# A flamingo block's prologue in chunks of 512 tokens, with the first key differences and twelve scales on GpSimd

### What does this kernel compute?

```python
Q = jnp.einsum('bsm,hmd->bhsd', _layernorm(x), Wq)      # 16 heads of 64
K = jnp.einsum('bsm,hmd->bhsd', ctx, Wk)                # ctx: 1601 x 256
V = jnp.einsum('bsm,hmd->bhsd', ctx, Wv)
scores = jnp.einsum('bhsd,bhtd->bhst', Q, K) / jnp.sqrt(jnp.asarray(64, Q.dtype))
O = jnp.einsum('bhst,bhtd->bhsd', jax.nn.softmax(scores), V)
x = x + jnp.tanh(g_xattn[0]) * (transpose(O) @ Wo)
# then x + tanh(g_ffn[0]) * ffn(_layernorm(x)), not touched by the change
```

### What does the change do?

The prologue is put in another order. The statistics, the deviation and the scales of the first four token tiles come first; the other tiles' statistics stand among Q0's steps, and their twelve scales are on GpSimd. The transposes of chunks 1 to 3 (10 to 15) come after units 3, 7 and 10, in the bank pair that the units of the prologue gave up: these now alternate between two bank pairs (SHALLOW) instead of three. The first pair's key differences are made by GpSimd from the copies in SBUF, in three steps each, with `psum_p` as scratch; ScalarE makes the high part of the keys from PSUM and then the copy. GpSimd's high half of the context stands first in its list, and its low half last. T0 comes after two of the four early units.

```diff
@@ -60,7 +60,9 @@
 OUT3 = ["D3'", "Oa3'", "Ob3'"]
 PREP = [f"{k}{n}" for k in "KQV" for n in range(4)]
 BEFORE_M = ["K0", "K1", "K2", "K3", "Q0"]
-WITHIN_M = {2: "Q1", 6: "V0", 10: "V1", 14: "V2"}
+WITHIN_M = {6: "Q1", 9: "V0", 12: "V1", 14: "V2"}
+TURNED_WITHIN = {3: 10, 7: 12, 10: 14}
+SHALLOW = 2
 PROLOGUE = BEFORE_M + [WITHIN_M[n] for n in sorted(WITHIN_M)] + ["T0"]
 D_AT, OA_AT, OB_AT, T_AT = (2, 14), (6, 18), (8, 20), (9, 21)
 PREP_AT = {0: "V3+", 7: "V0", 10: "K0", 12: "K1", 19: "V1", 22: "K2", 24: "K3",
@@ -265,6 +267,7 @@
         desk_full, desk_free = sem("desk_full"), sem("desk_free")
         hi_ready, zeroed = sem("hi_ready"), sem("zeroed")
         head_zero, k_copied, k_apart, d_ready = sem("head_zero"), sem("k_copied"), sem("k_apart"), sem("d_ready")
+        first_d = sem("first_d")
         max_full, max_free, nm_ready = sem("max_full"), sem("max_free"), sem("nm_ready")
         sc_full, exp_done, pv_done = sem("sc_full"), sem("exp_done"), sem("pv_done")
         added, den_inv = sem("added"), sem("den_inv")
@@ -302,6 +305,10 @@
                 src = [((xn if n < 16 else xn2)[:, 4 * c + j, kt * P:(kt + 1) * P], P) for j in range(4)]
                 return (src, xn_ready, 4 * c + 4) if n < 16 else (src, xq_ready[c % 2], c // 2 + 1)
 
+        def turn_bank(n):
+
+            return quad[2 + n % 2] if 10 <= n < 16 else quad[n % 4]
+
         def weights_from(n):
 
             if n < 8:
@@ -467,12 +474,36 @@
                             weights_low(k, p + 1)
                     add(p, i)
 
+            def first_differences(n):
+
+                c0, w = k_cols(n)
+                cols, d = slice(c0, c0 + w), psum_p[:, 0, 0:w]
+                pool.wait_ge(desk_free, n + 1)
+                if n:
+                    pool.wait_ge(first_d, 3 * n)
+                nc.gpsimd.tensor_tensor(d, k_all[:, APART + c0:APART + c0 + w], k_all[:, cols], ALU.subtract)\
+                  .then_inc(first_d, 1)
+                pool.wait_ge(first_d, 3 * n + 1)
+                nc.gpsimd.tensor_copy(d_hi[0][:, cols], d).then_inc(first_d, 1)
+                pool.wait_ge(first_d, 3 * n + 2)
+                nc.gpsimd.tensor_tensor(d_lo[0][:, cols], d, d_hi[0][:, cols].bitcast(F32), ALU.subtract)\
+                  .then_inc(first_d, 1)
+
             pool.wait_ge(zeroed, 4)
-            weights_low("Q", 0)
+            pool.wait_ge(head_zero, 1)
             pool.wait_ge(took_act, 4)
             pool.wait_ge(took_dve, 4)
             for kt in range(KT):
                 nc.gpsimd.tensor_copy(ctx_hi[:, kt, :], ctxT[:, kt, :]).then_inc(ctx_high, 1)
+            weights_low("Q", 0)
+            first_differences(0)
+            first_differences(1)
+            pool.wait_ge(rs_ready, 2)
+            for j in range(4, TOK):
+                nc.gpsimd.tensor_scalar(xn[:, j, :], xacc[:, j, :], mv[:, j, 0:1], rs[:, j:j + 1],
+                                        ALU.subtract, ALU.mult).then_inc(xn_ready, 1)
+            first_differences(2)
+            first_differences(3)
             for kt in range(KT):
                 pool.wait_ge(ctx_high, kt + 1)
                 nc.gpsimd.tensor_tensor(ctx_lo[:, kt, :], ctxT[:, kt, :], ctx_hi[:, kt, :].bitcast(F32),
@@ -498,9 +529,10 @@
         def _(act):
             def take_turned(n, dst, cols, extra=None):
                 act.wait_ge(turned, n + 1)
-                last = nc.scalar.activation(dst, quad[n % 4][:, 0:cols], ACT.Copy)
+                bank = turn_bank(n)
+                last = nc.scalar.activation(dst, bank[:, 0:cols], ACT.Copy)
                 if extra is not None:
-                    last = nc.scalar.activation(extra, quad[n % 4][:, cols - 1:cols], ACT.Copy)
+                    last = nc.scalar.activation(extra, bank[:, cols - 1:cols], ACT.Copy)
                 last.then_inc(took_act, 1)
 
             def desk_piece(p, name, b):
@@ -521,9 +553,13 @@
                     c0, w = k_cols(n)
                     copied = k_all[:, APART + c0:APART + c0 + w]
                     act.wait_ge(desk_full, desk_before(p, name) + 1)
-                    nc.scalar.activation(copied, bank[:, 0:w], ACT.Copy).then_inc(k_copied, 1)
-                    act.wait_ge(k_copied, q * 4 + (n + 1))
-                    nc.scalar.activation(k_hi[to][:, c0:c0 + w], copied, ACT.Copy).then_inc(hi_ready, 1)
+                    if prologue:
+                        nc.scalar.activation(k_hi[to][:, c0:c0 + w], bank[:, 0:w], ACT.Copy).then_inc(hi_ready, 1)
+                        nc.scalar.activation(copied, bank[:, 0:w], ACT.Copy).then_inc(desk_free, 1)
+                    else:
+                        nc.scalar.activation(copied, bank[:, 0:w], ACT.Copy).then_inc(k_copied, 1)
+                        act.wait_ge(k_copied, q * 4 + (n - 3))
+                        nc.scalar.activation(k_hi[to][:, c0:c0 + w], copied, ACT.Copy).then_inc(hi_ready, 1)
                 if k == "W":
                     dst, w = weights_to(int(name[1:]))
                     act.wait_ge(desk_full, desk_before(p, name) + 1)
@@ -556,22 +592,30 @@
             nc.scalar.activation(sd[:, 0:1], epst[:, :], ACT.Sqrt).then_inc(table_in, 1)
             for n in range(0, 8, 2):
                 take_turned(n, *turned_to(n))
-            for name in PROLOGUE:
-                if name == "K1":
-                    weights_high("Q", 0)
-                if name == "K2":
-                    act.wait_ge(stats, TOK)
-                    act.wait_ge(table_in, 1)
-                    nc.scalar.activation(sd[:, :], mv[:, :, 1], ACT.Sqrt, bias=epst[:, :]).then_inc(sd_ready, 1)
-                    act.wait_ge(g_in, 32)
-                    nc.scalar.activation(tg[:, :], gates[:, :], ACT.Tanh).then_inc(tg_ready, 1)
-                if name == "Q0":
-                    for n in (8, 9):
-                        take_turned(n, *turned_to(n))
+            def deviations(tiles, so_far):
+
+                act.wait_ge(stats, so_far)
+                nc.scalar.activation(sd[:, tiles], mv[:, tiles, 1], ACT.Sqrt, bias=epst[:, :]).then_inc(sd_ready, 1)
+
+            act.wait_ge(table_in, 1)
+            desk_piece(-1, "K0", 0)
+            deviations(slice(0, 4), 4)
+            weights_high("Q", 0)
+            for name in ("K1", "K2", "K3"):
                 desk_piece(-1, name, 0)
-                if name == "Q0":
-                    for n in range(10, 16):
-                        take_turned(n, *turned_to(n))
+            for n in (8, 9):
+                take_turned(n, *turned_to(n))
+            desk_piece(-1, "Q0", 0)
+            deviations(slice(4, TOK), TOK)
+            for n in range(UNITS):
+                if n in TURNED_WITHIN:
+                    for m in (TURNED_WITHIN[n], TURNED_WITHIN[n] + 1):
+                        take_turned(m, *turned_to(m))
+                if n in WITHIN_M:
+                    desk_piece(-1, WITHIN_M[n], 0)
+            act.wait_ge(g_in, 32)
+            nc.scalar.activation(tg[:, :], gates[:, :], ACT.Tanh).then_inc(tg_ready, 1)
+            desk_piece(-1, "T0", 0)
 
             def exp(p, i):
                 rows = key_tile(i % TT)
@@ -698,7 +742,7 @@
 
             def unit_max(g, n, deep):
 
-                bank = mpair[(g * UNITS + n) % 3] if deep else mpair[0]
+                bank = mpair[(g * UNITS + n) % SHALLOW] if deep else mpair[0]
                 j, u = n // 4, n % 4
                 if n == 0 and not (isinstance(g, int) and g == 0):
                     dve.wait_ge(nm_ready, g)
@@ -724,14 +768,12 @@
                 if k == "K":
 
                     c0, w = k_cols(n)
-                    if isinstance(p, int) and p == -1 and n == 0:
-                        dve.wait_ge(head_zero, 1)
-                    dve.wait_ge(k_copied, q * 4 + (n + 1))
+                    dve.wait_ge(k_copied, q * 4 + (n - 3))
                     nc.vector.tensor_tensor(bank[:, 0:w], bank[:, 0:w], k_all[:, c0:c0 + w], ALU.subtract)\
                       .then_inc(k_apart, 1)
-                    dve.wait_ge(k_apart, q * 4 + (n + 1))
+                    dve.wait_ge(k_apart, q * 4 + (n - 3))
                     nc.vector.tensor_copy(d_hi[to][:, c0:c0 + w], bank[:, 0:w]).then_inc(d_ready, 1)
-                    dve.wait_ge(d_ready, q * 4 + (n + 1))
+                    dve.wait_ge(d_ready, q * 4 + (n - 3))
                     nc.vector.tensor_tensor(d_lo[to][:, c0:c0 + w], bank[:, 0:w],
                                             d_hi[to][:, c0:c0 + w].bitcast(F32), ALU.subtract).then_inc(desk_free, 1)
                 if k == "O":
@@ -804,35 +846,33 @@
                 kt, c = n % 2, n % 8 // 2
                 cols = slice(c * CHUNK, (c + 1) * CHUNK)
                 dve.wait_ge(took_act, n - 3)
-                nc.vector.tensor_tensor(xn_lo[:, kt, cols], quad[n % 4], xn_hi[:, kt, cols].bitcast(F32),
+                nc.vector.tensor_tensor(xn_lo[:, kt, cols], turn_bank(n), xn_hi[:, kt, cols].bitcast(F32),
                                         ALU.subtract).then_inc(took_dve, 1)
 
```

(62 more changed lines are left out.)

### What did one profiled run look like?

One profiled execution on the slowest core, in us unless ns is written; L12 is line 12 of the kernel. 1 busy time (PEld: TensorE's weight loads), 2 busy tenths in 40 slices (PEclk: granted clock), 3 DMA queues, 4 the chain that ended last, 5 costly groups with the idle time before them and its releaser, 6 DMA issues.

```text
span 1427.6 us, 20433 instructions
## 1 busy us (share of the span) xinstructions
PE 1287.2 (90%) x7146; PEld 712.4 (50%) x7146; DVE 968.3 (68%) x1279; ACT 606.7 (42%) x739; POOL 952.1 (67%) x426
## 2 busy tenths in 40 slices
PE   4799999999999999999999999999998889599238
PEld 3555545554555455545554555455544334277127
DVE  6756667666766667667766667666767885758982
ACT  3244444444444344444444344444443334247730
POOL 3078787878787778788778677887787787302100
PEclk8899999999999999999999999999999999699669
DMA  4000000000000000000000000000001000000001
GB/s 120 5 8 1 1 3 14 1 1 4 14 1 1 3 16 1 1 1 15 1 1 2 17 1 1 1 16 1 1 1 49 1 1 1 22 1 1 0 0 59
DMA packets 24437, 13.91 MB, mean 10 GB/s; under 512 B 13962, under 2 KB 24076, under 8 KB 24332
## 3 DMA queue, kind: packets, MB, share of 16 engines
q1 hardware_dynamic: 24332, 12.53, 3.1%
HBM read 10.29 MB, written 2.10 MB: 9 GB/s over the span
## 4 chain that ended last, share of the span: by engine, by line
PE 63%; DVE 30%; issue 3%; ACT 2%; POOL 1%; DMA 0%; DVEq 0%; SPq 0%; POOLq 0%
PE scores L1020 19%; PE desk L1020 17%; PE ob L1020 15%; DVE mx L706 11%; PE mb L1020 11%; DVE desk L758 8%; DVE lanes L894 1%; POOL psum_p L454 1%; PE scores L1037 1%; DVE o_sb L761 1%; DVE xacc L742 1%; DVE gate L992 1%; ACT up L665 1%; DVE gate L965 1%; DVE st L686 1%
## 5 line engine op out<-in xcount | busy, mean ns | idle before, releaser
L454 POOL TENSOR_TENSOR psum_p<-psum_p,ring 128x1024 f32<-128x1024 f32 (+1 forms) x352 | 838.2, 2381 | 144.3 <-ACT ring L583 109.4
L706 DVE TENSOR_REDUCE mx<-mb 128x2 f32<-128x800 f32 x499 | 495.4, 993 | 296.1 <-PE mb L1020 296.1
L583 ACT ACTIVATE ring<-scores 128x1024 f32<-128x1024 f32 (+1 forms) x416 | 404.1, 1022 | 392.9 <-PE scores L1020 392.9
L1020 PE MATMUL ob<-ring,v_pair 128*64 128x512 f32 (+1 forms) x1664 | 406.2, 607 | 0.3 <-ACT o_sb L594 0.3
L1020 PE MATMUL mb<-k_hi,q_hi 64*128 64x400 f32 x998 | 215.4, 428 | 39.0 <-DVE mx L706 22.8
L1020 PEld LDWEIGHTS mb<-k_hi,q_hi 64*128 64x128 f32 x998 | 94.3, 185 | 262.2 <-DVE mx L706 156.6
L1020 PEld LDWEIGHTS ob<-ring,v_pair 128*64 128x64 f32 (+1 forms) x1664 | 103.2, 136 | 176.6 <-issue 139.4
L1020 PE MATMUL scores<-q_hi,d_hi 64*128 64x512 f32 (+1 forms) x832 | 167.1, 397 | 0.0
L1020 PE MATMUL scores<-q_hi,d_lo 64*128 64x512 f32 (+1 forms) x832 | 166.1, 394 | 0.0
L1020 PE MATMUL scores<-q_lo,d_hi 64*128 64x512 f32 (+1 forms) x832 | 165.9, 394 | 0.0
L450 POOL TENSOR_TENSOR psum_p<-ring 128x1024 f32<-128x1024 f32 x32 | 75.8, 2369 | 131.7 <-ACT ring L583 104.8
(11 more groups left out here) (186 smaller groups left out, 1168.5 us busy)
## 6 DMA issues: line engine op xcount, KB each, us to landing
xacc<-in_x SPq DMA_DIRECT2D x4, 512.0 KB, 6.2
out<-xacc SPq DMA_DIRECT2D x4, 512.0 KB, 2.9
v_pair<-in_ctx SPq DMA_DIRECT2D x2, 768.0 KB
w_k<-in_L_xattn_Wk SPq DMA_DIRECT2D x16, 64.0 KB, 2.0
w_q<-in_L_xattn_Wq SPq DMA_DIRECT2D x16, 64.0 KB, 2.0
w_v<-in_L_xattn_Wv SPq DMA_DIRECT2D x16, 64.0 KB, 2.1
w_o<-in_L_xattn_Wo SPq DMA_DIRECT2D x8, 128.0 KB, 2.1
shift<-nmT SPq DMA_DIRECT2D x64, 2.0 KB
```

The lines of the kernel that those rows point to most:

```text
L454: nc.gpsimd.tensor_tensor(acc, acc, ring[0:rows, i % RING, :], ALU.add).then_inc(added, 1)
L583: nc.scalar.activation(ring[0:rows, i % RING, :], sc[i % 2][0:rows, :], ACT.Exp, scale=SCALE)\
L706: nc.vector.tensor_reduce(mx[:, :, j, u], bank[:, :, 0:MPIECES[u][1]], AX.X, ALU.max)\
L1020: return nc.tensor.matmul(out_, lhsT, rhs, start=start, stop=stop, skip_group_check=onto)
```

### How long did it take before?

| | |
|---|---|
| median of 3 runs | 1427.71 us (1427.52 to 1428.52) |
| profiled execution: time, span | 1429.4 us, 1427.6 us |
| mean granted TensorE clock | 0.953 of full speed |
| busy: PE, DVE, ACT, POOL | 90%, 68%, 42%, 67% of the span |
| chain that ended last | PE 63%, DVE 30%, issue 3%, ACT 2%, POOL 1% |

### What happened to the run time?

Run time stayed within half a per cent, down by 0.38%.

The kernel after takes 1423.69 us (median of 10 runs, 1419.11 to 1425.2), the kernel before, run with it, 1426.93 us. The ratio is 0.9962, 95% interval [0.9949, 0.9975]: about 5.4 us faster. The two medians by themselves differ by less, 3.2 us; the ten runs of either kernel spread over 6 to 8 us. The profiled execution of after took 1424.48 us with a span of 1422.7 us, 4.9 us less than before's 1427.6 us.

The account below looks back on a forecast made before the run. VectorE's chain bounds the first window's start (63.3 us): first maximum at 25 to 29 us, plus 23 us work and 7 us waits, ends maxima at 55 to 59, 4 to 8 earlier; forecast 1421.5 us, 8 in 10 between 1415.5 and 1426.5.

Parts of the forecast that it names:

- The window's start: End of the prologue's maxima on VectorE: forecast at 55 to 59 us, 4 to 8 us earlier than before.
- an earlier start move the end by as much: Chunks' windows behind the first: they follow in a fixed order, so an earlier start moves the end equally.
- the first maximum at 25 to 29 us: VectorE in the prologue: first maximum forecast to start between 25 and 29 us, not at 41.
- 23 us of VectorE's work: Behind the first maximum: 20 maxima of 0.92 us, six lower halves of 0.6, second query's lower half, small pieces.
- 7 us of waits: VectorE's waits behind the first maximum: two-bank products and the wait for GpSimd's first scales, 7 us by estimate.
- The four held scales: VectorE's first four scales: begun near 16 us, under GpSimd's new differences, they may again take up to 5 us.
- GpSimd's new differences in this place: GpSimd near 16 us: its new key differences were expected to run while VectorE made the first four scales.
- From the end of these scales to the first query: Prologue, first four scales' end to first query: 7.0 us, as in the kernel before (27.91 to 34.91).
- the second reciprocal and GpSimd's first scales: Transposes after the fourth unit: they wait for both of these, about 2 us.
- each query or value product between the units: Prologue with two banks for three: each product of 2 to 3.3 us leaves VectorE idle about a microsecond.
- GpSimd's list: GpSimd in the prologue: its list, with 7.1 us for the context's low half, ends by about 47 us, before its first addition.

### Why was the prediction right, and where its steps were wrong?

**The main cause.** The kernel is faster because VectorE, which sets when the first window starts, lost two burdens: its key differences, about 6.8 us, and 3.7 us in which its scales stood held, that is, were kept waiting inside their own duration, behind GpSimd. The window starts when the 20th row maximum of the prologue ends, at 63.15 us before and 57.07 us after. It is not the new order that brought this. In the old order, with the differences on GpSimd, all 16 scales on VectorE and GpSimd's context low half and differences made to wait for those scales, the 20th maximum ended at 53.77 us, 9.4 us earlier than before and 3.3 us earlier than in the changed kernel. With the low half made to wait (and the small low part of the query's weights put behind the context's high half) and nothing else, it ended at 59.52 us, 3.6 us earlier than before.

Two pairs give the price of the new order. With the differences on GpSimd, all scales on VectorE and none of them held, the 20th maximum ended at 56.06 us in the new order, with its two banks, and at 53.77 us in the old: the order and its banks together cost 2.3 us. Which of the two costs it was not tried. With the differences on VectorE and again no scale held, it ended at 61.14 us in the new order with GpSimd's twelve scales and at 59.52 us in the old with all scales on VectorE: all of this together costs 1.6 us. GpSimd's twelve scales were a poor bargain too: with them back on VectorE, in the changed kernel, it ended 1.0 us earlier (56.06 against 57.07 us), though the times of these two kernels can't be told apart. Each of these figures is from one traced execution. Counted from the first layernorm statistic, whose start differed by up to 1.2 us between the traces, the three prices are 2.7, 2.3 and 0.9 us: they keep their sign.

**Faster, and by how much.** The forecast was 1421.5 us, 6.2 us less than 1427.71; the measured median is 1423.69 us, and the measured ratio, 0.9962, is 5.4 us. The window's start was to come 4 to 8 us earlier and came 6.1 us earlier. The prediction let an earlier start move the end by as much. For a third of the kernel it did: the negated maxima of the chunks between 90 and 483 us began 6.3 to 6.7 us earlier than before. Behind that the lead moved with TensorE's granted clock: it was 7.4 us at 1100 us and 9.9 us at 1142 us, where in between the kernel before had stretches of 5 us at 0.73 and 0.79 and the kernel after none, and 6.6 us at the last chunk (1172.37 against 1178.97 us), where the kernel after had stretches at 0.69, 0.63 and 0.66 and the kernel before none. That this is near 6.1 us again is luck. In the old order with GpSimd out of the way the lead was 9.5 us at 483 us and 14.7 us at the last chunk.

**Where the sum came from.** The prediction put the first maximum at 25 to 29 us and added 23 us of VectorE's work and 7 us of waits. Measured were 25.00 us, 23.0 us and 9.0 us, so the sum was right in its work and 2 us short in its waits, and the earliest start of the range made up for them. What it did not ask is whether the early start is worth having. The first maximum began 16.3 us earlier than before, but six lower halves and their transposes, which stood ahead of the maxima before, stood between them now, and new waits with them: 10.2 of the 16.3 us were gone at the last maximum. In the old order with GpSimd out of the way the first maximum began at 32.70 us, 7.7 us later than in the changed kernel, and the 20th ended 3.3 us earlier.

**The four held scales.** The prediction said that a scale takes 1.27 us while GpSimd makes the context's low half, and that the first four, begun near 16 us, might again take up to 5 us. The 1.27 was an average over four. One of before's scales took 3.64 us, as long as the GpSimd instruction beside it, and the median one 0.40. VectorE and GpSimd of the kernel before:

```profile
23.61 3.64 DVE L819 TENSOR_SCALAR ring<-xacc,mv,rs 128x256 f32<-128x256 f32 x1
...
23.50 3.61 POOL L478 TENSOR_TENSOR ctx_lo<-ctxT,ctx_hi 128x1602 fp32r<-128x1602 f32 x1
```

After the change four scales took 1.38 us, from 14.86 to 16.24 us, because GpSimd was idle from 14.96 to 16.82 us, waiting for the high part of the query's weights, which ScalarE made when their load had landed. The prediction had GpSimd's new differences in this place, and they came later, from 17.51 us; so the four short scales were luck. An earlier load could have closed the gap; this wasn't tried. From the end of these scales to the first query took 8.1 us (to 24.36 us), where 7.0 were forecast. What a hold costs where there is no gap was seen when the differences were put on GpSimd in the old order and nothing made GpSimd wait: eight scales took 14.25 us, where they take 2.67 us unheld, and the 20th maximum ended at 67.17 us, 4.0 us later than before.

**The waits.** The prediction put them at 7 us by estimate: about 2 us for the second reciprocal and GpSimd's first scales, and about a microsecond for each query or value product between the units. There are four of these products, so its terms make 6 us, not 7. The total is near the 9.0 us measured, from terms that missed either way. The wait for the scales was mis-sized most: it was 5.92 us, since one takes GpSimd 1.23 us. With a copy of the same size, 0.35 us each, which leaves out the normalisation of twelve tiles, it fell to 2.44 us and the 20th maximum ended 3.4 us earlier, at 53.69 us. The products cost 1.86 us behind the second query, nothing behind the first two value products, 1.11 us behind the third. The second query's six products took 2.93 us at TensorE's lower clock level, 0.50 (1.2 GHz); the first two rows are the kernel after, the third the run with copies (length, busy us of PE, PEld, DVE, ACT, POOL, then the granted clock, DMA share, GB/s):

```profile
30.00:35.00 5.00, 2.93 (x12) 2.07 (x12) 0.33 (x1) 1.19 (x2) 5.00 (x5) 0.50 0.00 0
35.00:40.00 5.00, 3.79 (x10) 2.35 (x10) 3.66 (x5) 0.12 (x1) 5.00 (x5) 0.50 0.00 0
...
30.00:35.00 5.00, 3.75 (x13) 2.18 (x13) 3.71 (x5) 1.00 (x2) 4.71 (x8) 0.50 0.00 0
```

TensorE's idle time of 4.65 us for GpSimd's scales is not needed for the low clock there: with copies this idle time was 0.92 us, and the same six products took 2.93 us again.

**GpSimd's list.** It was to end by about 47 us and ended at 53.17 us, 6 us late, as its twelve scales alone took 14.50 us. This cost nothing: its first addition began at 62.52 us.

**The 1.2 us between 6.1 and 4.9.** The profiled execution gained 4.9 us, from a start 6.1 us earlier. Near 1184 us TensorE idled for 2.26 us, as it did before the change, but here the granted clock then fell. Stretches of the kernel after (start and end, length, busy us of PE, PEld, DVE, ACT, POOL, then the granted clock, DMA share, GB/s):

```profile
1182.00:1184.00 2.00, 0.09 (x2) 0.00 (x0) 2.00 (x7) 1.15 (x2) 1.86 (x2) 1.00 0.00 0
1184.00:1186.00 2.00, 1.66 (x6) 0.74 (x7) 0.48 (x2) 0.49 (x1) 1.53 (x1) 0.61 0.00 0
1186.00:1188.00 2.00, 2.00 (x8) 0.48 (x4) 0.28 (x1) 0.00 (x0) 0.00 (x0) 0.54 0.00 0
```

Eight value products took 3.28 us there instead of 1.94, and the lead of 6.6 us was 5.0 us behind them. The same idle time stands in the traces of all eight kernels of this case: in six of them the eight products behind it took 1.94 us, and 3.33 us with only the context's low half late in the old order. So the fall does not come with the change; what decides it stays open. The runs' times go with the granted clock: of the runs of the kernel before, 1433.18 us had a mean of 0.952 and 1425.61 us one of 0.962. Between the runs of one kernel the spread is some 6 us (1419.11 to 1425.2 us after the change). So the order of kernels that differ by 3 us is read here from the end of the 20th maximum: the ratios of the changed kernel, 0.9962 [0.9949, 0.9975], and of the old order with GpSimd out of the way, 0.9944 [0.9914, 0.9974], overlap.

### What carries over to other kernels?

Before an operation is moved to GpSimd, look at which VectorE operations run at that moment: operations that are held for the length of GpSimd's instructions can cost more than was moved, and a wait that keeps GpSimd behind VectorE's urgent operations can decide whether the move gains or loses (here 9.4 us gained against 4.0 us lost, in the old order). When a change reorders and off-loads at once, run the off-load in the old order before crediting the order: an early first result is worth only what the last one gains. And read such a change at the point that it moves: behind it, falls of the clock moved the lead by more than 3 us in either direction.

### What did the runs show of the hardware that was not expected?

- A VectorE scale with its tensors in SBUF waits for the whole of a GpSimd instruction: 3.64 us beside one of 3.61 us, against 0.40 us alone. The Trainium skill, SBUF — State Buffer, section "SBUF: two separate sides", says that the port pair which the two engines share is locked for a whole instruction and not divided; the trace agrees, with 0.40 us against 3.64. The layernorm statistics, also from SBUF, were not held: after the change four took 1.40 us (0.35 us each) at 20.64 us, in the midst of GpSimd's differences; before it 16 took 5.32 us (0.33 us each), mostly with GpSimd idle.
- GpSimd's scale of 128x256 with two per-partition operands from SBUF took 1.224 to 1.232 us, a copy of the same size 0.35 us (4.16 / 12), VectorE's scale 0.33 us (3.96 / 12). The Trainium skill, GPSIMD Engine Reference, section "4.1 Engine selection", says that one-input elementwise operations run at roughly line rate on GpSimd: the copy agrees (0.35 us), the scale does not (1.23 us), and here the measurement decides. Whether the per-partition operands make the difference was not tried.
